# Drain of an attention stage: four rows of the next weight split by GpSimd, one row's products ahead of the transpositions, and a low-rank transposition two products later

**Profile.** How to read it: one execution, slowest core, us unless ns; L and a number is a source line. 1 busy time by engine, 2 the same in 40 slices (tenths; PEclk the granted TensorE clock), 3 DMA queues, 4 the chain that set the end, 5 groups by cost and what they waited for, 6 DMA issues and landing times.

```text
span 1214.2 us, 20224 instructions
## 1 busy us (share of the span) xinstructions
PE 1187.5 (98%) x7376; PEld 1064.5 (88%) x7376; DVE 642.1 (53%) x1206; ACT 375.6 (31%) x1157; POOL 303.9 (25%) x182
## 2 busy tenths in 40 slices
PE   8999999999999999999889999999999999999998
PEld 8999988888888888888889997888888888888887
DVE  5213137787887788878863226444443433333344
ACT  5212114555555555455433124111111111111110
POOL 0000124334334444433210001232222222222220
PEclk9999999999999999999989999999999999999999
DMA  6111032111111111110302314111111111111110
GB/s 247 36 36 52 9 113 82 59 46 44 51 43 43 43 52 51 43 52 26 136 22 87 108 70 140 53 52 60 59 53 52 52 52 52 52 52 52 52 35 35
DMA packets 30307, 74.53 MB, mean 61 GB/s; under 512 B 4290, under 2 KB 8898, under 8 KB 30274
## 3 DMA queue, kind: packets, MB, share of 16 engines
q1 hardware_dynamic: 30274, 74.07, 17.5%
HBM read 57.28 MB, written 16.78 MB: 61 GB/s over the span
## 4 chain that ended last, share of the span: by engine, by line
PE 84%; ACT 7%; DVE 7%; DMA 1%; issue 0%; POOL 0%; SPq 0%; DVEq 0%; ACTq 0%
PE psum L368 21%; PE psum L1540 19%; PE psum L1498 14%; PE psum L987 14%; ACT prob L715 5%; PE psum L1049 4%; PE psum L1515 2%; PE psum L1034 2%; PE psum L1019 2%; PE psum L1523 2%; DVE prob L916 2%; DVE prob L920 2%; DVE smax L918 2%; PE psum L1006 2%; ACT prob L717 1%; PE psum L1531 1%
## 5 line engine op out<-in xcount | busy, mean ns | idle before, releaser
L368 PE MATMUL psum<-c_high_low,w_h 128*128 128x256 f32 (+1 forms) x1344 | 239.8, 289 | 6.6 <-ACT w_h L478 5.1
L1540 PE MATMUL psum<-fr_h,c_high_low 128*128 128x512 f32 (+1 forms) x768 | 213.0, 361 | 0.1
L368 PEld LDWEIGHTS psum<-c_high_low,w_h 128*128 128x128 f32 x1344 | 206.2, 194 | 7.4 <-issue 5.0
L987 PE MATMUL psum<-p_h,c_high_low 128*128 128x512 f32 (+1 forms) x768 | 196.6, 359 | 0.5 <-DVE qkv L944 0.5
L368 PE MATMUL psum<-c_high_low,w_l 128*128 128x256 f32 (+1 forms) x704 | 178.9, 281 | 5.2 <-DVE w_l L350 5.2
L1498 PE MATMUL psum<-w_h,c_high_low 128*128 128x512 f32 x512 | 170.2, 397 | 1.3 <-DVE w_l L1323 1.3
L1540 PEld LDWEIGHTS psum<-fr_h,c_high_low 128*128 128x128 f32 x768 | 136.5, 188 | 22.6 <-issue 0.3
L987 PEld LDWEIGHTS psum<-p_h,c_high_low 128*128 128x128 f32 x768 | 133.5, 188 | 13.4 <-issue 0.7
L1540 PE MATMUL psum<-fr_l,c_high_low 128*128 128x512 f32 (+1 forms) x384 | 138.3, 360 | 0.0
L368 PEld LDWEIGHTS psum<-c_high_low,w_l 128*128 128x128 f32 x704 | 128.4, 195 | 5.6 <-DVE w_l L350 5.6
L1381 POOL TENSOR_TENSOR x_out<-x,spare 128x1024 f32<-128x1024 f32 x16 | 38.8, 2423 | 349.5 <-DMA out<-x_out 330.2
(11 more groups left out here) (145 smaller groups left out, 2000.4 us busy)
## 6 DMA issues: line engine op xcount, KB each, us to landing
ring<-in_x_t SPq DMA_DIRECT2D x32, 256.0 KB, 2.6
attn_scratch<-ring SPq DMA_DIRECT2D x16, 512.0 KB, 2.6
ring<-attn_scratch SPq DMA_DIRECT2D x32, 256.0 KB, 2.8
ring<-in_x_tok SPq DMA_DIRECT2D x16, 512.0 KB, 3.4
out<-x_out SPq DMA_DIRECT2D x15, 512.0 KB, 3.2
ring<-in_wqkv_t SPq DMA_DIRECT2D x11, 512.0 KB, 4.8
ring<-in_last_t SPq DMA_DIRECT2D x10, 512.0 KB, 4.5
a_raw<-in_lora_a SPq DMA_DIRECT2D x32, 128.0 KB, 2.1
```

What stands on the lines that cost most here:

```text
L368: mm = pe.matmul(to, stationary, moving, start=start and n == 0, stop=k == KT - 1 and n == len(passes) - 1, skip_group_check=True)
L987: mm = pe.matmul(to, sx[:, k, :], moving(w, n, k), start=first, stop=False, skip_group_check=True)
L1540: mm = pe.matmul(b_ps[:, n, 0:cols.stop - cols.start], s[:, k, :], w[:, k, cols], start=first, stop=n == 2 and k == KT - 1 and s is x1t_l)
```

**Starting point.**

| What | Value |
|---|---|
| the profiled execution's own time, its span | 1216.07 us, 1214.2 us |
| TensorE matmul busy over the span | 1187.5 us (98%) |
| VectorE, ScalarE, GpSimd busy over the span | 642.1, 375.6, 303.9 us |
| granted TensorE clock, 590 to 600 us and 610 to 620 us | 1.00, 1.00 |
| granted TensorE clock, 600 to 610 us | 0.83 |
| granted TensorE clock, 620 to 625 us | 0.76 |
| granted TensorE clock, 625 to 630 us | 0.55 |
| granted TensorE clock, 630 to 645 us | 1.00 |
| one split of a row (128x1024) on VectorE, median | 1226 ns |
| last projection ends, drain begins | about 589 us |
| last product of the drain ends | about 641.3 us |

**Task.**

```python
x = x + _L0_attn_ref(_L0_cond_ref(x, itok_B_0_2, W, lora_A, lora_B_w), w_qkv, b_qkv, w_o, b_o)
x = x + _L0_ffn_ref(_L0_cond2_ref(x, itok_B_0_7, W2, Wr, A, B), W_base, b_base, W_router, A, B)

def _L0_cond_ref(...):
    base = jnp.einsum('bsi,oi->bso', x, W)
    low = jnp.einsum('bsi,bir->bsr', x, lora_A[labeler_index])
    return base + jnp.einsum('bsr,or->bso', low, lora_B_w) * LORA_SCALING
```

**Change tried.** GpSimd takes the low parts of rows 1, 5, 6 and 7 of the second fold's weight; VectorE keeps rows 0, 2, 3 and 4. Two splits wait on the shared count `w_low`, so that it still rises in order of rows. ScalarE copies the high part of row 7 ahead of the first exponential. On VectorE the sum of the first half's exponentials goes ahead of the second half's masking and maximum. In the last step TensorE does row 6 ahead of the first `transpose_p` and row 7 ahead of the first `attend`. In every one of the 16 units, two of the six products that stood behind `transpose_down` now stand ahead of it.

```diff
@@ class Fold
-    def low_w(self, dve, k):
+    def low_w(self, dve, k, after_other=False):
         dve.wait_ge(self.w_high, k + 1)
+        if after_other:
+            dve.wait_ge(self.w_low, k)
         dve.tensor_tensor(self.w_l[:, k, :], self.w_raw[k], self.w_h[:, k, :].bitcast(F32), ALU.subtract).then_inc(self.w_low, 1)
@@ scalar, step
                     fold2.high_w(act, 6)
+                    fold2.high_w(act, 7)
                 exp_scores(v, 0, main)
-                if not main:
-                    fold2.high_w(act, 7)
                 exp_scores(v, 1, False)
@@ gpsimd, step
             v = u - 1
+            if score and not main:
+                fold2.low_w(pool, 1, after_other=True)
             if score:
                 pool.wait_ge(rot_re, v + 1)
...
                 split_x(u + 1, 0)
+            if score and not main:
+                fold2.low_w(pool, 5, after_other=True)
+                fold2.low_w(pool, 6)
+                fold2.low_w(pool, 7)
             if score:
                 normalise(v, 0)
@@ vector, step
                 inverse_sum(w, 1)
-                fold2.low_w(dve, 7)
                 fold2.low_lora(dve)
-            if score and not main:
-                fold2.low_w(dve, 1)
             if value:
                 probs_low(w, 1)
             if score and not main:
-                fold2.low_w(dve, 2)
+                fold2.low_w(dve, 2, after_other=True)
                 fold2.low_w(dve, 3)
...
                 else:
+                    inverse_sum(v, 0)
                     less_max(1)
-                    fold2.low_w(dve, 5)
-                    inverse_sum(v, 0)
-                    fold2.low_w(dve, 6)
@@ tensor, parts
-            return [[(3, p) for p in every] + rest[0]] + rest[1:]
+            return [[(3, p) for p in every] + rest[0] + rest[1][:2], rest[1][2:], rest[2]]
@@ tensor, last_values
             v = UNITS - 1
+            fold2.first(pe, KT - 2)
             transpose_p(v, 0)
-            fold2.first(pe, KT - 2)
+            fold2.first(pe, KT - 1)
             attend(v, 0)
-            fold2.first(pe, KT - 1)
             transpose_p(v, 1)
```

**Estimate beforehand.** The prediction took TensorE, busy 98% of the span, to bound the kernel. About 8 us from the drain and over 2 us from the units summed to 10 us, giving 1205.6 us, range 1202.5 to 1209.5.

**After the run.** About level: a run takes 0.48% less time than it did.

The changed kernel takes 1209.53 us (median of 5 runs, 1209.09 to 1210.75), the kernel before beside it 1215.53 us (1214.71 to 1215.73). The ratio is 0.9952, with a 95% interval of 0.9938 to 0.9965: 6.0 us faster.

What follows compares the result with a forecast made beforehand.

Steps and rivals of the forecast that it cites:

- the gain of 0.15 us a unit from the later low-rank transposition: In each unit, two more products ahead fill TensorE's 0.3 us wait for the low-rank copy; 0.15 us stays, over 2 us in all.
- The three old waits go, 7.5 us: In the drain, TensorE's waits of 2.1, 3.0 and 2.3 us for rows 1, 5 and the normalised probabilities all go.
- New waits of 0.8 us and some 2 us: In the drain: 0.8 us for the low probabilities, some 2 us ahead of the second transposition and the low-rank products.
- GpSimd and VectorE exclude each other on operands in SBUF: In the drain, GpSimd's whole split takes about 2.5 us; row 1's delays the rotation about 2 us, rows 6 and 7 the softmax.
- 2 to 3 us of the clock loss come back: In the drain, the clock falls around TensorE's waits, costing some 4 us; 2 to 3 us of that should go.
- about 8: The drain's whole forecast gain in us, from waits and clock loss removed, less the new waits.
- TensorE gets row 6 to do meanwhile, and the work ahead covers most of the softmax's delay: In the drain, TensorE's row 6 work and other work ahead cover most of the delay from GpSimd's splits; no separate size.
- The strongest way to the other side: Four GpSimd splits, 10 us, hold up VectorE; softmax chain grows 5 us, waits only change place: 1220 us; slower given 0.03.

**Why the prediction was right or wrong.**

The main cause of the measured 6.0 us is that TensorE waits less in the drain, because VectorE no longer makes the low parts of the next weight's rows 1, 5, 6 and 7 and sums the first half's exponentials as soon as they are there. TensorE's waits there fell from 7.51 to 3.47 us, 4.04 us; another 1.67 us came from the clock, which fell to its lower level twice in the old drain (granted clock 0.83 from 600 to 610 us, 0.76 and 0.55 from 620 to 630 us) and once in the new (0.74 from 630 to 635 us). Together that is the drain's 5.71 us. With the splits of rows 5, 6 and 7 back on VectorE, and with them the old places of the first half's sum and of ScalarE's copy of row 7, the kernel took 1217.04 us beside 1216.34 us for the kernel before: nothing is left of the gain. With TensorE's old order as well, so that only row 1's split (and the low-rank transposition) stayed changed, it took 1214.25 us beside 1216.73 us, a ratio of 0.9978: row 1 is worth about 2.5 us by itself. With row 1's split alone put back, TensorE's 2.1 us wait for that row was in the trace again; the time, 1211.65 us beside 1216.34 us, is a ratio of 0.9956 and can't be told from the changed kernel's 0.9952.

No run parts the splits of rows 5 to 7 from the earlier sum. By the traces row 5's wait (3.05 us) went with its split, and the softmax got shorter in two ways: the sum of the first half's exponentials had begun 4.3 us after they were ready, 1.1 us of it row 5's split, and now begins at once; and GpSimd's two normalisations fell from 2.75 to 1.90 us each, since VectorE no longer splits rows 6 and 7 beside them.

The forecast was 1205.6 us, with 1202.5 to 1209.5 as the range: a gain of 10 us where 6.0 came. The direction, the place and most of the mechanism were right, and the size too large, just outside the range. The step that failed is the gain of 0.15 us a unit from the later low-rank transposition; the new order on TensorE did not pay either. Point by point:

- *The three old waits go, 7.5 us.* They did: 2.1 and 3.0 us for rows 1 and 5, and all but 0.2 us of the 2.3 us for the first normalised probabilities.
- *New waits of 0.8 us and some 2 us.* They measured 0.6 us and 2.65 us, with 0.2 us more; the net was 4.0 us where 4.7 was forecast. The long one was mis-sized for want of VectorE's queue: the second half's exponentials were ready at about 622.7 us, but VectorE had the first half's probabilities to split ahead of their sum, and began the sum at 624.8 us. With the sum put first the wait fell to 0.17 us, but a wait of 1.72 us for the low-rank weight came in its place, and the kernel took 1209.68 us.
- *GpSimd and VectorE exclude each other on operands in SBUF.* Right, as far as these traces go. GpSimd's split took 2.40 us (2.5 forecast), the rotation's first product 2.61 us instead of 0.82, and the subtraction of the maximum 3.04 instead of 1.22 us, while the masking that reads PSUM stayed at 1.22 us. The Trainium skill, "SBUF — State Buffer", section "Who interferes with whom", says that a VectorE instruction with two SBUF inputs contends with a GpSimd instruction that reads SBUF, and that one with at most one SBUF input, outside the two-port modes, doesn't; this trace agrees, with these numbers. The forecast used this as a price only; that it also gives something back, the 0.85 us on each of GpSimd's normalisations, was not in it.
- *2 to 3 us of the clock loss come back.* By the two profiled executions 1.7 us did, of 3.3 us (the old drain less its waits, 45.94 us, against 42.6 us at the full clock) where some 4 were put. The long new wait of 2.65 us was followed by a slow stretch of its own, granted clock 0.74 from 630 to 635 us. The forecast counted the new wait but gave it no clock loss. The forecast also added the drain's terms up to "about 8", where they make 7.2; the drain gave 5.7.
- *TensorE gets row 6 to do meanwhile, and the work ahead covers most of the softmax's delay.* This was not what paid. With TensorE's order alone as before, the wait moved from the second transpositions (2.65 us) to the first (3.09 us), and the kernel took 1209.12 us, the same within the spread. With the splits back on VectorE the new order even cost time: 1217.04 us (ratio 1.0004) with it, 1214.25 us (ratio 0.9978) without. With the splits on GpSimd the softmax of the second half, not TensorE's order, sets when the drain ends.
- *0.15 us a unit stays from the later low-rank transposition, over 2 us in all.* This is the step that failed, and the largest single miss. The forecast had rightly seen that the low-rank operand comes last, behind VectorE's sums, but left room of 0.15 us ahead of it and doesn't say from what. The merged chain of waits, which puts a border at 561.08 us ahead of a unit's final products, would give such room; the timeline has them start at 560.94 us, and their operand was ready at 560.88 us. The wait for it lay hidden behind the transposition's, and only changed its place: 15 waits of 0.3 us ahead of the final products now. The unit's period is 27.63 us with the move and before it. With all six products behind the transposition again, the kernel took 1210.15 us, a ratio of 0.9947 beside 0.9952.

The same unit in both kernels at that place, the kernel before first (start us, us, what, idle before it):

```profile
560.59 0.29 DVE L936 TENSOR_TENSOR lows<-psum,lows 32x128 fp32r<-32x128 f32 x1
560.94 0.97 PE L1066 MATMUL psum<-pb,lows 128*128 128x512 f32 x4
...
560.34 0.29 DVE L938 TENSOR_TENSOR lows<-psum,lows 32x128 fp32r<-32x128 f32 x1
560.68 0.97 PE L1068 MATMUL psum<-pb,lows 128*128 128x512 f32 x4 [0.32 <-DVE lows L938]
```

So of the missing 4 us some 2 are the units' term, and the rest is the drain's: 0.7 us in the waits, about 0.8 in the clock and 0.8 in the sum. (These make 4.3 us; the 0.3 us over are what the timed 6.0 us has beyond the drain's 5.7, less than one execution differs from another.) The strongest way to the other side, in which the splits hold up VectorE for 10 us, did not come: the four splits stretched only two of VectorE's operations noticeably, by 1.8 us each, since the masking, which reads PSUM, and the maximum kept their 1.22 us beside GpSimd's splits.

What stays open is how much of the timed 6.0 us is the clock. The waits can be read in each trace; whether the clock falls behind a wait differed between executions (below). Open too is how the gain of rows 5 to 7 divides between their splits and the earlier sum.

**What to carry to other kernels.**

When work is taken from a full engine to a slower one, look at what the full engine still does in a fixed order behind it: here TensorE's longest new wait came from a sum that stood second in VectorE's queue, and with that put first the next one from a copy that stood behind another in ScalarE's. A wait that stands ahead of one instruction can hide a second that ends just as late; before an order is changed to fill it, read the start of the next consumer and the end of its operand in the timeline, not in a merged chain. Changing TensorE's own order ahead of a softmax that ends last moved the idle time here, and took none away.

**What the runs showed of the hardware.**

The fall of the clock behind a wait is not the same from one execution to the next. Behind row 1's wait of 2.1 us the granted clock was 0.71 from 600 to 605 us in the kernel before, and 1.00 in the kernel with only that row put back, whose wait was 2.09 us. Behind a wait of 3.09 us, with TensorE's order put back, it stayed at 1.00; behind 2.65 us in the changed kernel it fell, to 0.74 from 630 to 635 us. The second unit's wait of 2.0 us ahead of its low-rank transposition was followed by a fall in some kernels and not in others that are alike up to there (stretch, its us, then us busy with instructions of TensorE's products, its weight loads, VectorE, ScalarE and GpSimd, then granted clock, DMA share, GB/s):

```profile
199.00:204.00 5.00, 3.53 (x21) 2.98 (x22) 3.64 (x6) 3.02 (x7) 4.52 (x4) 1.00 0.00 0
```

```profile
199.00:204.00 5.00, 3.65 (x16) 3.18 (x17) 3.65 (x6) 2.25 (x6) 4.52 (x4) 0.77 0.00 0
```

The first line is the changed kernel's, the second that of the kernel with row 1 back on VectorE. This is worth about 2 us a run: one kernel, with TensorE's order put back, took 1208.1 and 1208.2 us with a mean granted clock of 1.000, and 1210.1 and 1210.5 us with 0.997. Differences of a microsecond or two between kernels with such waits are therefore read from the waits in the traces rather than from single times.

A second thing concerns the exclusion. GpSimd's three splits followed one another without a break, and yet VectorE's subtraction of the maximum, begun at 612.33 us, got its turn between the second and the third: it ended at 615.37 us, and the third split, begun at 614.25 us, lasted 3.40 us in place of 2.40. In this place the two took turns by instruction, so that a row of three GpSimd operations held VectorE up for 1.8 us and not until the row's end at 617.64 us. In the four other kernels that keep these splits the same subtraction took 3.06 us.
